# Two buffers for each of the two row loads of the patch embedding, and waits at the head of TensorE's program

**Profile.** One profiled execution on the slowest core, in us unless ns is written; L12 is line 12 of the kernel. 1 busy time (PEld: TensorE's weight loads), 2 busy tenths in 40 slices (PEclk: granted clock), 3 DMA queues, 4 the chain that ended last, 5 costly groups with the idle time before them and its releaser, 6 DMA issues.

```text
span 455.7 us, 8003 instructions
## 1 busy us (share of the span) xinstructions
PE 426.7 (94%) x3218; PEld 364.9 (80%) x3218; DVE 261.2 (57%) x550; ACT 219.0 (48%) x369; POOL 106.6 (23%) x99
## 2 busy tenths in 40 slices
PE   2995999999999999999998999989999999999993
PEld 1563777877788778899988899888997998998972
DVE  4476789548862788982472653825537237255370
ACT  5446486354453423464543644736437155354470
POOL 1047889314201000054000154030200300201001
PEclk9999699999999999999999999999999999999997
DMA  8987431800000099855999999999999697830000
GB/s 265 265 267 227 138 93 46 252 2 0 1 1 2 2 335 387 314 159 149 323 387 380 369 377 363 389 385 367 341 362 346 219 315 286 290 138 21 0 1 28
DMA packets 47734, 97.90 MB, mean 215 GB/s; under 512 B 3601, under 2 KB 3875, under 8 KB 47692
## 3 DMA queue, kind: packets, MB, share of 16 engines
q1 hardware_dynamic: 44110, 88.99, 56.6%
q0 software_dynamic: 2592, 6.47, 4.7%
q10 hardware_dynamic: 990, 1.84, 1.5%
HBM read 87.06 MB, written 10.99 MB: 215 GB/s over the span
## 4 chain that ended last, share of the span: by engine, by line
PE 82%; DMA 7%; DVE 7%; issue 1%; ACT 1%; SPq 1%; POOL 0%; DVEq 0%; POOLq 0%; ACTq 0%
PE ps_s L1020 33%; PE ps_p L1020 24%; PE ps_t L1020 22%; DMA xt<-in_x 7%; DVE stats L746 2%; PE ps_t L1077 1%; PE ps_p L1216 1%; DVE nbias L755 1%; PE ps_t L1161 1%; DVE dsb L817 1%; DVE wout_lo L760 1%; DVE ssb L832 1%; DVE mv L748 0%; SPq L417 0%; DVE h L841 0%
## 5 line engine op out<-in xcount | busy, mean ns | idle before, releaser
L1020 PE MATMUL ps_s<-xTe,ring 128*128 128x150 f32 x1024 | 134.6, 291 | 3.6 <-issue 2.9
L1020 PEld LDWEIGHTS ps_s<-xTe,ring 128*128 128x128 f32 x1024 | 131.7, 189 | 6.0 <-issue 6.0
L760 DVE TENSOR_TENSOR wout_lo<-ring,wout_hi 128x512 fp32r<-128x512 f32 x128 | 84.3, 689 | 23.8 <-ACT wout_hi L711 23.3
L711 ACT ACTIVATE wout_hi<-ring 128x512 fp32r<-128x512 f32 x128 | 78.6, 626 | 6.8 <-PE ps_t L1020 3.4
L721 ACT ACTIVATE hmT<-ps_s 128x600 f32<-128x600 f32 x32 | 21.5, 671 | 109.7 <-PE ps_s L1020 109.7
L760 DVE TENSOR_TENSOR hm_lo<-hmT,hm_hi 128x512 fp32r<-128x512 f32 x32 | 22.1, 690 | 76.0 <-ACT hm_hi L715 76.0
L1020 PE MATMUL ps_t<-wout_hi,hm_hi 128*128 128x512 f32 x128 | 51.7, 404 | 0.5 <-DVE wout_lo L760 0.5
L1020 PE MATMUL ps_t<-wout_lo,hm_hi 128*128 128x512 f32 x128 | 50.0, 391 | 0.0
L1020 PE MATMUL ps_t<-wout_hi,hm_lo 128*128 128x512 f32 x128 | 50.0, 390 | 0.0
L573 POOL DMA_INDIRECT out<-eorow,to_idx x8 | 8.1, 1015 | 143.9 <-DVE eorow L989 73.2
L1020 PE MATMUL ps_p<-wtok_hi,xT_hi 128*120 128x512 f32 x64 | 28.4, 443 | 11.5 <-DVE wtok_lo L767 8.9
(11 more groups left out here) (169 smaller groups left out, 704.8 us busy)
## 6 DMA issues: line engine op xcount, KB each, us to landing
ring<-in_wi SPq DMA_DIRECT2D x32, 1024.0 KB, 15.1
ring<-in_wout SPq DMA_DIRECT2D x32, 1024.0 KB, 15.6
xq<-in_x_cols SPq DMA_DIRECT2D x8, 480.0 KB, 4.2
xt<-in_x SPq DMA_DIRECT2D x8, 480.0 KB, 5.9
xs_rows<-vsb SPq DMA_DIRECT2D x8, 301.2 KB, 5.0
raw<-in_w_tok SPq DMA_DIRECT2D x4, 512.0 KB, 6.8
out<-h SPq DMA_DIRECT2D x8, 240.0 KB, 8.1
h_rows<-h SPq DMA_DIRECT2D x8, 240.0 KB, 8.1
```

Source lines behind the costliest of these rows:

```text
L711: nc.scalar.activation(wouts[0][:, n % WB], ring[s][:, n % 4], ACT.Copy).then_inc(wo_hi, 1)
L760: return nc.vector.tensor_tensor(lo, src, hi.bitcast(F32), ALU.subtract)
L1020: return nc.tensor.matmul(o, a, b, start=first, stop=last, **kw)
```

**Starting point.**

| | us |
|---|---|
| median of 3 runs | 456.93 (455.43 to 458.74) |
| the profiled execution's own time | 457.48 |
| its span in the profile | 455.7 |
| TensorE busy in the span | 426.7 (94%) |
| VectorE busy | 261.2 (57%) |
| ScalarE busy | 219.0 (48%) |
| GpSimd busy | 106.6 (23%) |

**Task.**

```python
def _L0_tok_ref(x, W, b, g1, b1, g2, b2):
    x = x[:, :n_patch * TIN, :].reshape(bsz, n_patch, TIN * F)   # 64 x 15 rows of 1024
    x = layer_norm(x, g1, b1, EPS)
    x = jnp.einsum('bpd,dh->bph', x, W) + b                      # 1024 -> 512
    return layer_norm(x, g2, b2, EPS)
...
h = _L0_tok_ref(x, ...)
h = h + _L0_attn_ref(_layernorm(h, axis=-1), ...)                # 16 heads, linear attention
h = h + _L0_ffn_ref(_layernorm(h, axis=-1), ...)                 # top-1 of 8 experts, 512 -> 2048 -> 512
```

**Patch.** Rows and columns get a second buffer each. The second row buffer lies where the scores (`ssb`) and the first group's `kq` product are placed later, so GpSimd's first `kq` step waits for the last statistics; the second column buffer lies in the first two tiles of `vsb`, and so serves tiles 1 and 3 only, while tiles 0, 2, 4, 5, 6 and 7 use the first. Rows of tile t are asked for after the statistics of tile t - 2. Columns of tile t are asked for after the last tile with the same buffer was split. The loads of tile 1 are issued ahead of the step loop. TensorE's program begins with waits on a semaphore that GpSimd raises with its first memset: 170 calls, 85 waits in the built program. `PLAN` is unchanged.

```diff
--- before.py
+++ after.py
@@ -161,6 +161,8 @@
+FILL = 170
+
 CO_SEL = 0
 CO_MASK = CO_SEL + P
 CO_TRI = CO_MASK + TT
@@ -249,8 +251,8 @@
         at[0] = end
         wos = halves("wo", [P, KC, C])
         rows_at = at[0]
-        xq = place("xq", [P, KX, TT])
-        xt = place("xt", [TT, IN_DIM])
+        xq0 = place("xq0", [P, KX, TT])
+        xt0 = place("xt0", [TT, IN_DIM])
         xT_at = at[0]
         xT = halves("xT", [P, KX, TT])
         an = place("an", [TT, C])
@@ -279,6 +281,7 @@
         attT_at = at[0]
         attT = halves("attT", [P, KC, TT])
         t2T = place("t2T", [P, KC, TT])
+        vsb_at = at[0]
         vsb = place("vsb", [TT, NT, C])
 
         end, at[0] = at[0], anT_at
@@ -294,7 +297,16 @@
 
         at[0] = stage_at
         raw = [place(f"raw{s}", [P, KC, C]) for s in range(3)]
-        assert at[0] <= end - 4 * NT * C, "the staging reaches into vsb"
+        xt1 = place("xt1", [TT, IN_DIM])
+        assert at[0] <= attT_at, "the staging reaches into the column sums"
+
+        xq1 = nc.alloc_sbuf_tensor_at("xq1", [P, KX, TT], F32, offset=vsb_at)
+        assert KX * TT <= 2 * C
+        xts, xqs = (xt0, xt1), (xq0, xq1)
+
+        XQ_AT = (0, 1, 0, 1, 0, 0, 0, 0)
+        XQ_LOADS = [XQ_AT[:t + 1].count(XQ_AT[t]) for t in range(NT)]
+        XQ_AFTER = {t: max(u for u in range(t) if XQ_AT[u] == XQ_AT[t]) for t in range(2, NT)}
 
         at[0] = shared
         ring = [place(f"ring{s}", [P, KC, C]) for s in range(SLOTS)]
@@ -326,7 +338,8 @@
         z_out, z_set = sem("z_out"), sem("z_set")
         w_in = [sem(f"w_in{n}") for n in range(6)]
         wt_in = [sem(f"wt_in{n}") for n in range(4)]
-        x_in, xq_in, gains_in, pairs_in = sem("x_in"), sem("xq_in"), sem("gains_in"), sem("pairs_in")
+        x_in, xq_in = [sem(f"x_in{u}") for u in range(2)], [sem(f"xq_in{u}") for u in range(2)]
+        gains_in, pairs_in = sem("gains_in"), sem("pairs_in")
         slot_in = [sem(f"slot_in{s}") for s in range(SLOTS)]
         scat, h2_out, eo_out = sem("scat"), sem("h2_out"), [sem("eo_out0"), sem("eo_out1")]
         meta_in, res_in = sem("meta_in"), [sem("res_in0"), sem("res_in1")]
@@ -417,14 +430,14 @@
                 sp.dma_start(raw[n // 2][:, half], weights[n // 2][:, half]).then_inc(wt_in[n], 16)
 
             def load_x(t):
-                if t >= 1:
-                    sp.wait_ge(mv_rdy[0], t)
-                sp.dma_start(xt[:], x_t[t]).then_inc(x_in, 16)
+                if t >= 2:
+                    sp.wait_ge(mv_rdy[0], t - 1)
+                sp.dma_start(xts[t % 2][:], x_t[t]).then_inc(x_in[t % 2], 16)
 
             def load_xq(t):
-                if t >= 1:
-                    sp.wait_ge(xT_lo, 2 * t)
-                sp.dma_start(xq[:], x_cols[t]).then_inc(xq_in, 16)
+                if t >= 2:
+                    sp.wait_ge(xT_lo, 2 * (XQ_AFTER[t] + 1))
+                sp.dma_start(xqs[XQ_AT[t]][:], x_cols[t]).then_inc(xq_in[XQ_AT[t]], 16)
 
             load_xq(0)
             sp.dma_start(vec[:], cols).then_inc(vec_in, 16)
@@ -434,12 +447,16 @@
             load_x(0)
             sp.dma_start(fst[:], first).then_inc(fst_in, 16)
             sp.dma_start(gb[:], g2b2b[:, 2]).then_inc(gb_in, 16)
+            load_xq(1)
+            load_x(1)
             for step, i in schedule:
-                if step == "x_stats" and i + 1 < NT:
-                    load_x(i + 1)
+                if step == "x_stats" and i + 2 < NT:
+                    load_x(i + 2)
                 elif step == "xT_lo" and i % 2 == 1 and i // 2 + 1 < NT:
                     t = i // 2 + 1
-                    load_xq(t)
+                    for u, tile in XQ_AFTER.items():
+                        if tile == t - 1:
+                            load_xq(u)
                     if t == 1:
                         sp.dma_start(bcst[:, 0:2], g2b2b[0, 0:2].partition_broadcast(TT)).then_inc(gains_in, 16)
                         load_w(2)
@@ -524,6 +541,8 @@
                     per = lambda a: a.rearrange("p (b s) -> p b s", s=NPATCH)
                     pool.wait_ge(ks_rdy, i + 1)
                     pool.wait_ge(qk_sb, 2 * i + 2)
+                    if i == 0:
+                        pool.wait_ge(mv_rdy[0], NT)
                     if g == 1:
                         pool.wait_ge(h_ps, NT)
                     nc.gpsimd.tensor_tensor(per(kqs[g][:, m]), per(qTs[g][:, m]),
@@ -638,10 +657,11 @@
                 elif step == "xT_hi":
 
                     t, b = i // 2, i % 2
-                    act.wait_ge(xq_in, 16 * (t + 1))
+                    act.wait_ge(xq_in[XQ_AT[t]], 16 * XQ_LOADS[t])
                     if t >= 1:
                         act.wait_ge((h_mid, h_ps)[b], t)
-                    nc.scalar.activation(xT[0][:, KC * b:KC * (b + 1)], xq[:, KC * b:KC * (b + 1)], ACT.Copy).then_inc(xT_hi, 1)
+                    nc.scalar.activation(xT[0][:, KC * b:KC * (b + 1)],
+                                         xqs[XQ_AT[t]][:, KC * b:KC * (b + 1)], ACT.Copy).then_inc(xT_hi, 1)
                 elif step == "aT_hi":
                     u = i % HALF
                     act.wait_ge(aT_ps, i + 1)
@@ -767,8 +787,8 @@
                     nc.vector.scalar_tensor_tensor(wtok[1][:, i], raw[i // KC][:, i % KC], vec[:, i:i + 1],
                                                    wtok[0][:, i].bitcast(F32), ALU.mult, ALU.subtract).then_inc(wt_lo, 1)
                 elif step == "x_stats":
-                    dve.wait_ge(x_in, 16 * (i + 1))
-                    moments(0, i, xt[:], EPS_TOK)
+                    dve.wait_ge(x_in[i % 2], 16 * (i // 2 + 1))
+                    moments(0, i, xts[i % 2][:], EPS_TOK)
                 elif step == "x_rec":
                     dve.wait_ge(std_rdy[0], i + 1)
                     nc.vector.reciprocal(rstd[:, 0, i:i + 1], std[:, 0, i:i + 1]).then_inc(rec_rdy[0], 1)
@@ -780,8 +800,8 @@
                     reciprocals(3, i)
                 elif step == "xT_lo":
                     dve.wait_ge(xT_hi, i + 1)
-                    dve.wait_ge(xq_in, 16 * (i // 2 + 1))
-                    part = [w[:, KC * (i % 2):KC * (i % 2 + 1)] for w in (xq, *xT)]
+                    dve.wait_ge(xq_in[XQ_AT[i // 2]], 16 * XQ_LOADS[i // 2])
+                    part = [w[:, KC * (i % 2):KC * (i % 2 + 1)] for w in (xqs[XQ_AT[i // 2]], *xT)]
                     rest(part[2], part[0], part[1]).then_inc(xT_lo, 1)
                 elif step == "h_evac":
                     dve.wait_ge(h_ps, i + 1)
@@ -1041,6 +1061,11 @@
                         pe.wait_ge(wt_lo, k + 1)
                     ins = mm3(ps_p[0:TT, bank["embed", t]], of(xT, every, k), of(wtok, every, k), k == 0, k == KX - 1)
                 return ins
+
+
+
+            for _ in range(FILL):
+                pe.wait_ge(z_set, 1)
 
             for step, i in schedule:
                 if step == "bias":
```

**Effect.** The edit cost 2.3% of the run time.

The kernel became slower: 467.11 us (median of 4, 464.6 to 470.0) against 456.41 us before, a ratio of 1.0229 (95% interval 1.0156 to 1.0302). The profiled execution took 470.0 us, the longest of the four, with a span of 468.2 us against 455.7.

What follows compares the result with a forecast made beforehand. After about 78 us TensorE hardly waits, so the front, bound by the row loads, sets the end: 456.9 - 4 (tile 0 earlier) - 4 (clock back) + 2 (lost again) = about 451 us, range 445 to 457.

Steps and rivals of the forecast that it cites:

- The 85 waits should cost nothing: Head of TensorE's program: the waits stand where TensorE is idle for its first 8.9 us, so no cost.
- The gain of the second buffers: Front: 4 us from earlier rows of tile 0, 4 us from the clock, less 2 us lost again.
- VectorE's waits for the row loads would go: Front: with loads two tiles ahead, VectorE's waits for tiles 1 to 3 go; all its row-load waits total 7.1 us.
- turned about 4 us earlier behind a hole of 2.5 us: Front, TensorE: turning of tile 0 about 4 us earlier, its hole shrinking from 4.6 us to about 2.5 us.
- most of 4.1 us: Embeddings after the hole: clock 0.62 for 10.8 us costs about 4.1 us; most returns, as a 2.3 us hole cost none.
- The way to the slower side: Front: early loads push weights back, waits delay first embeddings some 3 us, clock falls as before: 459 us.
- The late weights: Front: extra loads, 0.96 MB before the value weights, delay weights that had slack; on the slower side they count.
- the waits delay the first embeddings by some 3 us: Front, part of the slower 459 us case: the waits at TensorE's head make the first embeddings some 3 us late.

**Why the prediction was wrong.**

The forecast was 451 us, with a range of 445 to 457; the kernel took 467.11 us, a ratio of 1.0229 to before.

- **"The 85 waits should cost nothing" is the step that failed, and it alone makes the kernel slower instead of faster.** Put into the kernel before and nothing else, the waits made it 469.13 us (ratio 1.0306); with the two second buffers and no waits it took 455.12 us (ratio 0.9974, not to be told from before). The forecast looked only at the time that they take at the head. Their main cost is at the other end: they push TensorE's whole program on by 85 instructions. The program is loaded in packets of about 256 instructions (31 packets of 16,384 bytes). Five of the eight experts have no more than 128 rows; behind their work TensorE jumps over 257 instructions, about one packet, and soon needs a packet that is not there yet. Before, the next border between two packets lay 30 to 33 products behind the jumps of experts 0 and 2, and a part of the load was hidden: gaps of 1.57 and 1.30 us, in which TensorE waited for nothing else that the profile shows. With 85 more instructions the jumps of experts 0, 2 and 6 themselves land on a packet that is not loaded: gaps of 3.27, 3.17 and 3.31 us, each with one instruction packet in it. That is 6.9 us more; the granted clock behind the gaps, 0.73 to 0.85 instead of 1.00, adds 7.1 us. With the waits but without the jumps (the five experts did the skipped products too) there was neither gap nor low clock. With 43 waits, done before TensorE had work, the time was still 463.81 us, and the two large gaps moved to 9 and 12 products behind the jumps, where 8.5 and 11.5 had been counted.
- The Trainium skill, Runtime: NRT & Kernel Launch, section Instruction fetch mechanics, says that instructions come in blocks of 16 KiB, 256 each, and that a taken branch whose target is outside the loaded window forces a DMA fetch. The trace agrees on the size (16,384 bytes a packet) and on the stall at a jump, 3.17 to 3.31 us in three places; the other gaps came 9 to 33 products behind a jump, at the next border.
- **The waits are not free at the head either.** They are met from the time that GpSimd's memset ends (2.12 us), but each takes 0.108 us (170 waits let TensorE start at 20.62 us, 85 at 11.44 us). TensorE would have started at about 8.1 us, so 85 are 3.3 us too many. Of these up to 1.9 us reached the experts: their first product is at 206.12 us with the waits and at 204.24 us without, in one execution each; another with the same head had it at 205.44 us.
- **The gain of the second buffers was mis-sized: forecast at about 6 us, it was 1.4 us between the medians (456.54 and 455.12 us), not clear of nothing, and 3.2 us in the profiled pair.** So without the waits too the kernel would have stayed 4 us above the forecast. That VectorE's waits for the row loads would go was right: of 7.1 us between 20 and 80 us, 0.5 us is left. What was mis-sized is how much of it reaches TensorE. The normalized rows of tile 0, which TensorE turns (transposes) behind a hole in its work, were to be turned about 4 us earlier behind a hole of 2.5 us; with the buffers alone they came 1.3 us earlier (44.90 instead of 46.21 us), behind 4.0 us. VectorE's work between had become slower: in that run an instruction on one element a partition took 1.27 us instead of 0.16, start and end together with a subtraction of GpSimd, and two splits of the columns took 2.81 us instead of 1.23, while GpSimd was at work too. That GpSimd held them is read from these times and not shown by a run. This is VectorE's and then GpSimd's timeline (start us, us):

```profile
33.86 2.81 DVE L780 TENSOR_TENSOR xT_lo<-xq,xT_hi 128x480 fp32r<-128x480 f32 x2
...
40.41 1.27 DVE L775 SCALAR_TENSOR_TENSOR nbias<-mv,rstd 120x1 f32<-120x1 f32 x1
```

```profile
40.40 1.27 POOL L536 TENSOR_TENSOR wk_lo<-raw,wk_hi 128x512 fp32r<-128x512 f32 x1
```

- The Trainium skill, SBUF — State Buffer, section SBUF: two separate sides, says that VectorE and GpSimd share a pair of ports under an exclusive lock, which a VectorE instruction with two SBUF inputs also needs against a GpSimd instruction that reads SBUF. The trace agrees with it: both kinds of instruction that took longer have two inputs in SBUF, and so has GpSimd's subtraction beside the 1.27 us. No run here took GpSimd's work away.
- **The clock came back in part only.** The forecast gave back most of 4.1 us, because the hole would shrink to 2.5 us and one of 2.3 us had cost no clock. The hole stayed at 4.0 us with the buffers alone; from 47 to 57 us the granted clock was 0.79 against 0.63 before, and in the whole change, from 46.8 to 57 us, 0.70. Two other runs had the hole at 2.4 us (the waits alone, and 43 waits with the buffers): 0.83 and 0.89 from 47 to 57 us, so shorter holes go with a higher clock here, but not with the full one.
- The way to the slower side was named with the wrong mechanism and size: late weights, late first embeddings and an unchanged clock, 459 us. The late weights did not matter (455.12 us with the same early loads and no waits). That the waits delay the first embeddings by some 3 us was about right (3.3 us), but with up to 1.9 us at the experts it is the small part of the loss; the large part, 13.8 us, came after the experts had started at 206 us.

**What to carry to other kernels.**

Instructions put in anywhere move everything behind them on the same engine. Where TensorE's program jumped over about a packet of instructions (257), the place of the jump in its packet set a stall of 0 to 4.4 us, and the clock mostly fell behind those of 3 us and more; so compare the "issue" gaps behind the jumps before and after any change, even one that adds only waits. A filler has to be counted in built instructions (here 170 calls made 85) and for all jumps, not for every second one. A wait of an engine that a change removes is worth only what the work around it lets through to the critical engine.

**What the runs showed of the hardware that was not expected.**

- A wait that is already met takes TensorE 0.108 us when many stand in a row (9.18 us for 85).
- The stall depends on where the border lies. The jump onto it: 3.17 to 3.31 us. 9 to 12 products behind it: 3.78 to 4.37 us. 14 and 18 products behind it: 1.29 and 0.55 us. 30 and 33 products behind it: 1.30 to 1.72 us. The traces give the sum: where the gap is at the jump or 14 and 18 products behind it, the packet starts 0.4 to 0.6 us after the jump; at 9 to 12 and at 30 to 33 products it starts 3.1 to 3.4 us after it. So 9 products are worse than none, as the packet is late and little work hides it. Why it starts at one of these two times stays open; the places of the jumps differ, and so does what else the DMA engines moved.
- In all 15 gaps of the profiled executions an instruction packet starts 2.4 to 2.9 us before TensorE goes on, even with the DMA engines nearly idle (share 0.05 in the last gap).
- Gaps of the same length left the clock alone or lowered it: behind 3.21 us it stayed at 1.00 in one run, behind 3.31 us it was 0.85 over the next 19.5 us in another.
